# Two output biases as TensorE products, and new priorities for the order of the work

### What does this kernel compute?

```python
x = ln(x + attn_L(x))          # L: 16 heads of 8, relative positions; ends in  ctx @ Wo.T + bo
x = ln(x + retention_R(x, c))  # R: decay mask, context c
x = ln(x + ffn_F(x))           # F: block FP4 quantisation of rows and hidden values
x = ln(x + attn_A(x))          # A: 64 heads of one element, causal
x = ln(x + attn_X(c, c, x))    # X: 16 heads, window and mask;       ends in  out @ Wo.T + bo
y = ln1(x + attn_M(x))         # M: 16 heads;                        ends in  o @ wo.T + bo
x = ln(x + ln2(y + moe_E(y)))  # E: 8 experts of 256
```

### What was edited?

The bias of L and X is now added as M's already was: behind the output product TensorE adds ones by the bias row to the same sum, and GpSimd's additions to the rows are gone with their signal. In the setup the bias of L is prepared as one row and no longer spread over 128 rows, and X needs no preparation. The scheduler's constants are all new, a constant for each engine, stage and kind (`KIND`) is added to the rank, and the cost it assumes for the transfer of the rows in A is 11.3 instead of 8.5 us.

```diff
-SKEW = 30
-HASTE = [-103.3, -120.8, -39.5, -115.1, -788.6, -170.5, 319.2]
-EARLY = [[-828.5, 188.8, -615.4, -58, -155.1, -129.9, -90.6, -121.8],
...
+SKEW = 37.8
+HASTE = [-84, -75.7, -48.4, -97.4, -919, -310, 422.2]
+EARLY = [[-826.8, 94.1, -444.3, -56.7, -133.7, -113.3, -110.2, -179.6],
...
+KIND = {('DMA', 'setup', 'w0'): -106.1, ('DMA', 'setup', 'w1'): -25.3, ('DMA', 'setup', 'raw'): 3.5, ('DMA', 'setup', 'x'): -38.9,
...
-    for i, x in enumerate("MLX"):
-        a = add("PE", "setup", "bo", i, 0.5 if i == 1 else 0.25, w1 if i == 1 else second, takes=[("T", ("setup", "bo", i))])
+    for i, x in enumerate("ML"):
+        a = add("PE", "setup", "bo", i, 0.25, w1 if i == 1 else second, takes=[("T", ("setup", "bo", i))])
...
-            qk = add("PE", s, "qk", j, {"L": 3.05, "X": 1.06, "M": 1.06}[s], q, kx, *(first_score if s == "L" else []),
+            qk = add("PE", s, "qk", j, {"L": 2.95, "X": 1.08, "M": 1.08}[s], q, kx, *(first_score if s == "L" else []),
...
-            if s != "M":
-                biased[s, j] = [add("POOL", s, "xb", j, 0.5, ("PE", s, "xT", j), *biased[s])]
-            out(s, j, 0.54 if s == "M" else 0.3, n, until_o=True)
+            out(s, j, 0.54, n, until_o=True)
...
-        sent = add("SP", "A", "rows", p, 8.5, kst, d2, *([("PE", "A", "dots", 16 * (p - 1) - 1)] if p > 1 else []),
+        sent = add("SP", "A", "rows", p, 11.3, kst, d2, *([("PE", "A", "dots", 16 * (p - 1) - 1)] if p > 1 else []),
...
-            rank[n] = SKEW * pair + (HASTE[at] + EARLY[at][int(pair)] if at >= 0 else 0.0) - way[n]
+            rank[n] = SKEW * pair + (HASTE[at] + EARLY[at][int(pair)] if at >= 0 else 0.0) + KIND.get(n[0:3], 0.0) - way[n]
...
-                        last = mm(o[:, 0:D], lhsT=x, rhs=w(wnames[s][3]), start=True, stop=s != "M")
-                        if s == "M":
-                            for due in T.taken(pe, ("setup", "bo", 0)):
+                        if s != "X":
+                            for due in T.taken(pe, ("setup", "bo", int(s == "L"))):
                                 pe.wait_ge(*due)
-                            last = mm(o[:, 0:D], lhsT=w("ones"), rhs=w("M_bo"), start=False, stop=True)
+                        mm(o[:, 0:D], lhsT=x, rhs=w(wnames[s][3]), start=True, stop=False)
+                        last = mm(o[:, 0:D], lhsT=w("ones"), rhs=w(wnames[s][4]), start=False, stop=True)
...
-                elif k == "xb":
-
-                    if s == "L":
-                        pool.wait_ge(x_loaded[i // 2], 16)
-                    for due in T.filled(pool, (s, "xT", i)):
-                        pool.wait_ge(*due)
-                    for due in T.taken(pool, ("setup", "bo", 1 if s == "L" else 2)):
-                        pool.wait_ge(*due)
-                    nc.gpsimd.tensor_tensor(X[:, i, :], X[:, i, :], w(wnames[s][4]), ALU.add).then_inc(sigs["biased"].next(step), 1)
...
-                    if s in "LX":
-                        for due in sigs["biased"].due(dve, (s, "xb", i)):
-                            dve.wait_ge(*due)
+                    if s == "L":
+                        dve.wait_ge(x_loaded[i // 2], 16)
```

More of the change, by code:

```diff
@@ L66 @@
 COUNTS = {"dots": 0.47, "apv": 1.5, "pv": 1.5, "tr": 0.9}
-SKEW = 30
-HASTE = [-103.3, -120.8, -39.5, -115.1, -788.6, -170.5, 319.2]
-EARLY = [[-828.5, 188.8, -615.4, -58, -155.1, -129.9, -90.6, -121.8],
[6 rows of a table removed]
+SKEW = 37.8
+HASTE = [-84, -75.7, -48.4, -97.4, -919, -310, 422.2]
+EARLY = [[-826.8, 94.1, -444.3, -56.7, -133.7, -113.3, -110.2, -179.6],
[6 rows of a table added]
+KIND = {('DMA', 'setup', 'w0'): -106.1, ('DMA', 'setup', 'w1'): -25.3, ('DMA', 'setup', 'raw'): 3.5, ('DMA', 'setup', 'x'): -38.9,
+        ('SP', 'setup', 'second'): 69.6, ('DMA', 'setup', 'second'): -10.8, ('SP', 'setup', 'experts'): -51.5, ('DMA', 'setup', 'experts'): 57.4,
+        ('DVE', 'setup', 'mb'): 15.9, ('PE', 'setup', 'bo'): 35.8, ('DVE', 'setup', 'bo'): -13, ('SP', 'R', 'ctx'): -59.1,
+        ('DMA', 'R', 'ctx'): -35.1, ('SP', 'X', 'mask'): -34, ('DMA', 'X', 'mask'): 35.4, ('SP', 'E', 'out'): -18.9,
+        ('DMA', 'E', 'out'): -19.1, ('PE', 'setup', 'rel'): -81.3, ('ACT', 'setup', 'rel'): -41.1, ('PE', 'setup', 'pos'): -47.3,
+        ('DVE', 'setup', 'pos'): 6.3, ('DVE', 'setup', 'wq'): -20.1, ('PE', 'setup', 'wT'): -22.9, ('ACT', 'setup', 'wT'): -8.1,
[36 rows of a table added]
 def columns(fields):
@@ L227, in out @@
             until("O", (s, j), ("PE", s, "oT", j))
-        a = add("PE", s, "oP", j, cost, t, *(biased[s] if s == "M" else []), takes=[("T", (s, "oP", j)), ("RES", (s, j))])
+        a = add("PE", s, "oP", j, cost, t, *biased.get(s, []), takes=[("T", (s, "oP", j)), ("RES", (s, j))])
         until("OT", (s, j), a)
-        normal(s, j, 0.8, a, *biased.get((s, j), []), final=1.8 if s == "M" else 0.85)
+        normal(s, j, 0.8, a, final=1.8 if s == "M" else 0.85)
         until("T", (s, "oP", j), ("DVE", s, "oP", j))
@@ L735, in build @@
         signal("probs_ready", "ACT", "ex")
-        signal("biased", "POOL", "xb")
         signal("var_ready", "DVE", "oP", ("E", "y"))
@@ L880, in fill @@
                     elif k == "bo":
-                        if i != 1:
+                        if i == 0:
                             pe.wait_ge(loaded2, 16)
[L883 to L889, removed]
+                        last = mm(o[0:1, 0:D], lhsT=w("bvc" if i else "M_bvc"), rhs=w("WoT" if i else "M_oT"), start=True, stop=True)
                     else:
@@ L1403, in do @@
                     elif k == "bo":
-                        if i:
-                            v.tensor_copy(w("bo" if i == 1 else "X_bo"), o[:, 0:D]).then_inc(T.free_of(step), 1)
-                        else:
+                        if i == 0:
                             dve.wait_ge(loaded2, 16)
-                            row = w("M_bo", 1)
-                            v.tensor_tensor(row, o[0:1, 0:D], row, ALU.add).then_inc(T.free_of(step), 1)
+                        row = w("bo" if i else "M_bo", 1)
+                        v.tensor_tensor(row, o[0:1, 0:D], row, ALU.add).then_inc(T.free_of(step), 1)
                     elif k == "pos":
```

### What does the profiler show before the change?

How to read it: one execution, slowest core, us unless ns; L and a number is a source line. 1 busy time by engine, 2 the same in 40 slices (tenths; PEclk the granted TensorE clock), 3 DMA queues, 4 the chain that set the end, 5 groups by cost and what they waited for, 6 DMA issues and landing times.

```text
span 949.3 us, 22721 instructions
## 1 busy us (share of the span) xinstructions
PE 841.2 (89%) x8633; PEld 611.6 (64%) x8633; DVE 661.4 (70%) x1659; ACT 685.9 (72%) x1949; POOL 260.9 (27%) x513
## 2 busy tenths in 40 slices
PE   7997988998886984898799899999988999989996
PEld 6996657996664643555467655574555567757875
DVE  5866746668799768767889967654796377774642
ACT  4666969667866653787777678798888988885842
POOL 0200100002154243243122546242224124133232
PEclk9999999999997896899799999999999999999999
DMA  3000000000200322020000202210001100000000
GB/s 116 1 1 1 2 1 2 1 1 1 78 24 9 57 83 52 8 47 1 8 1 6 48 6 56 48 44 8 2 7 29 21 1 2 7 8 1 7 7 11
DMA packets 27594, 19.37 MB, mean 20 GB/s; under 512 B 17344, under 2 KB 25664, under 8 KB 27232
## 3 DMA queue, kind: packets, MB, share of 16 engines
q1 hardware_dynamic: 27488, 17.93, 7.8%
HBM read 12.94 MB, written 5.18 MB: 19 GB/s over the span
## 4 chain that ended last, share of the span: by engine, by line
PE 52%; DVE 20%; ACT 19%; issue 4%; DMA 2%; SPq 2%; POOL 2%; POOLq 0%; DVEq 0%; ACTq 0%
PE ps_T L952 12%; ACT scores L1222 10%; PE ps_T L1144 5%; PE ps_T L979 4%; ACT scores L1246 4%; DVE least L1493 4%; PE ps_T L1111 4%; PE ps_T L988 4%; DVE scores L1484 4%; PE ps_T L971 4%; PE ps_T L1156 3%; ACT weightsT L1226 2%; PE ps_T L968 2%; PE ps_T L1089 2%; PE ps_T L1096 1%
## 5 line engine op out<-in xcount | busy, mean ns | idle before, releaser
L1288 POOL TENSOR_TENSOR statistics<-statistics,epsilon 128x1 f32<-128x1 f32 x128 | 25.8, 202 | 515.3 <-DVE statistics L1386 515.3
L1222 ACT ACTIVATE scores<-scores,least 128x128 f32<-128x128 f32 x512 | 154.0, 392 | 14.2 <-DVE least L1493 14.0
L979 PE MATMUL ps_T<-weights,scores 128*128 128x128 f32 x768 | 122.0, 299 | 33.9 <-ACT scores L1222 15.0
L1246 ACT ACTIVATE scores<-ps_T 128x512 f32<-128x512 f32 x256 | 134.8, 624 | 21.7 <-PE ps_T L1096 20.9
L979 PEld LDWEIGHTS ps_T<-weights,scores 128*128 128x128 f32 x768 | 92.2, 152 | 59.9 <-issue 23.6
L1226 ACT COPY weightsT<-ps_T 128x512 f32<-128x512 f32 x192 | 102.9, 613 | 12.9 <-PE ps_T L979 12.0
L1212 ACT COPY positions<-ps_T 128x512 f32<-128x512 f32 x128 | 74.6, 589 | 40.5 <-PE ps_T L952 40.5
L1484 DVE TENSOR_TENSOR scores<-ps_T,positions 128x512 f32<-128x512 f32 x128 | 79.7, 679 | 7.2 <-PE ps_T L971 7.1
L1144 PE MATMUL ps_T<-xT,positions 128*128 128x256 f32 x256 | 76.4, 396 | 2.5 <-ACT positions L1254 1.2
L1493 DVE TENSOR_REDUCE least<-scores 128x4 f32<-128x512 f32 x128 | 78.6, 674 | 0.0
L1289 POOL TENSOR_TENSOR statistics<-statistics,minus_half 128x1 f32<-128x1 f32 x128 | 73.0, 570 | 10.0
(11 more groups left out here) (223 smaller groups left out, 1670.8 us busy)
## 6 DMA issues: line engine op xcount, KB each, us to landing
positions<-k_rows SPq DMA_DIRECT2D x32, 72.0 KB
positions<-q_rows SPq DMA_DIRECT2D x32, 72.0 KB
positions<-in_experts SPq DMA_DIRECT2D x1, 2048.0 KB, 9.8
q_rows<-positions SPq DMA_DIRECT2D x8, 192.0 KB, 2.4
positions<-in_weights SPq DMA_DIRECT2D x1, 1271.5 KB, 6.8
x<-in_x SPq DMA_DIRECT2D x8, 128.0 KB, 4.6
positions<-in_mask SPq DMA_DIRECT2D x8, 128.0 KB, 2.2
positions<-in_ctx SPq DMA_DIRECT2D x8, 128.0 KB, 3.9
```

What stands on the lines that cost most here:

```text
L979: last = pe.transpose(o[:, S * n:S * n + S], Sb[:, slot["S", (s, "qk", (i, b))], S * n:S * n + S], ident)
L1222: ins = A(dst[:, S * x:S * x + S], src[:, S * x:S * x + S], ACT.Exp, scale=-1.0, bias=least[:, n, x:x + 1])
L1246: ins = A(Sb[:, slot["S", step], :], o[:], ACT.Exp)
```

### How long did it take before?

| | before |
|---|---|
| median of three executions | 954.12 us |
| the profiled execution: its own time, its span | 951.12 us, 949.3 us |
| TensorE products, busy | 841.2 us, 89% of the span |
| ScalarE, VectorE, GpSimd busy | 685.9, 661.4, 260.9 us |
| mean granted TensorE clock | 0.955 of full speed |

### What happened to the run time?

Change in run time: -0.7%.

The median fell from 953.61 us (16 executions) to 947.1 us (16 executions, 942.35 to 948.92): the ratio is 0.993, with a 95% interval from 0.9905 to 0.9955. Measured again beside the last of the experiments, the kernel after took 0.9907 (0.9866 to 0.9948) of the kernel before. So the change gains about 6.5 us, some half of the 12 us forecast, inside the range. The ratios leave out disturbed executions, the medians hold all, so the two can differ by some tenths of a per cent.

A forecast was written before the change was run, and what follows sets the result against it. TensorE was taken to bound the kernel. The terms, 12 us for added products less 15, 4 and 5 us from the new order, sum to -12 us, from 954 to 942 us, with a range of 924 to 962 us.

The forecast's parts named there:

- TensorE bounds the kernel: Where the change acts, TensorE is the limit: busy for 841.2 of 949.3 us, idle for 108 us.
- GpSimd's additions are off the path: In L, GpSimd's additions are 10.0 us of busy time on an engine busy for 27%, not in the way.
- the added products cost 12 us: 32 more bias products on TensorE are 12.4 us, up to 17.6 us; by itself this part costs 12 us.
- the order gains 24 us: The new order cuts TensorE's many small waits: 15 us at 300 to 400 us, 4 transfer, 5 start and end.
- The largest part, 15 us: The stretch from 300 to 400 us, busy for 78.1 us, comes up to the 93% of 800 to 900 us.
- The start and the end, put at 5 us: The start and the last 49.3 us, of which 10.5 us are idle, give perhaps 5 us.
- 4 us come from the transfer of the rows in A: TensorE's 5.2 us of waits for the rows' transfer in A, now scheduled as longer, give perhaps 4 us.
- the new order might only move the idle time: Strongest counter-case: TensorE is already as full as dependences allow and the added products remain, 966 us; no chance of its own.

The follow-up runs named there:

- the last of the experiments: Four bias products per item instead of one in L and X: on the kernel after 954.13 us (0.9989 of before), in the old order 965.64 us (1.0104).

### Why was the prediction right, and where its terms were wrong?

The main cause of the measured gain is the new order. With the new order alone, GpSimd still adding the biases, the kernel took 0.995 of the time before (0.9912 to 0.9987); with the bias by TensorE alone, in the old order, 1.0029 (0.9989 to 1.0068); both together 0.993 (0.9905 to 0.9955).

- **That TensorE bounds the kernel, and that GpSimd's additions are off the path: right for the old order.** With the additions left out there and nothing in their place, the kernel took 0.9981 of the time before, with an interval that holds 1 (0.9933 to 1.0028).

- **That the added products cost 12 us: wrong by size, and the first term that failed.** The prediction took the price from the busy time of M's 16 products, 6.2 us, which counts each as 0.39 us. But neighbouring products overlap: the bias product starts 0.22 us after the product before it, so 32 occupy about 7 us. And the time rises by less still. Four products per item instead of one, 96 more, moved the kernel from 947.17 to 954.13 us on one chip, 2.3 us for 32. In these runs the mean granted clock rose as well, from 0.941 to 0.955 up to 0.962 to 0.967. Brought to one clock by the line that the executions themselves draw (6.5 us for 0.01), the price is 4 to 6 us for 32, close to what they occupy. So the products do take TensorE's time, and with four per item a higher clock gives back about half of it or more (an estimate). For the one product of the change that is not shown: in the new order the kernel took 0.993 with it and 0.9929 without any bias, at mean clocks of 0.948 to 0.950 and 0.942 that overlap from execution to execution; in the old order 1.0029 and 0.9981, some 4.6 us (not resolved by the intervals), at nearly the same clock (0.949 and 0.948).

- **That the order gains 24 us: wrong by size, the other term.** It gains about 5 us by the ratio with the additions on GpSimd (0.995), and 6 to 10 us at equal clock. The largest part, 15 us, assumed that the stretch from 300 to 400 us comes up to a busy share of 93%. It rose from 78.1 to 85.3 us, but 400 to 500 us fell from 90.1 to 88.4, its clock from 0.93 to 0.86, and 500 to 600 us fell from 90.3 to 87.8. From 300 to 600 us together TensorE is busy for 258.6 us before and 261.5 us after: the weak stretch was mostly moved on rather than mended. Busy time was won elsewhere, at 100 to 200 us and at 800 to 900 us (the stretch that had served as the goal), at clocks of 0.98 to 1.00. In four profiles of the old order TensorE is busy there for 91.6 to 93.1 and 92.7 to 93.4 us, in six of the new one for 96.9 to 97.6 and 97.5 to 97.9 us, whatever the form of the bias: some 10 us less idle time. The start and the end, put at 5 us, gave under 2: the first 100 us are idle for 12.1 us before and 11.2 after, the last stretch for 10.5 and 9.9. The products were priced too high and the order's gain too high, the two errors have opposite signs in the sum, and so it came out near by luck.

- **That 4 us come from the transfer of the rows in A: about right, by an estimate.** TensorE's wait of 5.2 us for it is gone after the change. With seven of eight transfers left out, the old order became some 3 us faster at equal clock and the new one not at all. As timed they took 0.9993 (0.9954 to 1.0031) and 0.9881 (0.9832 to 0.9929) of before: the transfer is not the whole of the order's gain, and its own part is not resolved.

- **That the new order might only move the idle time: it did not.** TensorE's idle time is 108.1 us before and 95.5 us with the new order and GpSimd's additions; with one product per item it is 102.5 us in the old order and 92.4 us in the new, with four 99.6 and 89.0 us. So 10 to 13 us less go with the order and not with the form of the bias. The listed waits of TensorE's products in the profiles before and after, summed by what ended them (issue: nothing that the profile shows):

| us | ScalarE | VectorE | DMA | GpSimd | issue |
|---|---|---|---|---|---|
| before | 42.2 | 33.8 | 11.8 | 4.0 | 3.2 |
| after | 38.8 | 35.6 | 3.5 | 0.0 | 0.4 |

The waits for DMA fell most, by 8.3 us, of which the rows are 5.2 us; no profile of the new order has a wait for them. Smaller waits for a load of weights or the context, 3.0 us before and none after, come and go from profile to profile (up to 1.8 us in others of the new order), and no run took them out. The rest is spread over many waits, and the largest single ones are other ones: 6.5 us for VectorE's scores before, 5.8 us for VectorE's positions after.

- **What stays open.** How the gain of the order beyond the transfer, 3 us or more at equal clock, divides among these waits. Nor is it shown which of the order's three changes (the new constants, the constants by kind, the new cost of the transfer) brought it: each of them makes the scheduler choose anew throughout, and undoing one was not tried.

### What carries over to other kernels?

The busy time of a group of short products is no price for adding more of them: read the distance from one start to the next in the timeline, and the time of a chain of several against that of one. In a kernel whose granted clock is below full in some stretch, look at the clock of each execution beside its time before two medians are compared; here a line through time and clock brought the standard deviation of 28 executions of the kernel before from 4.2 us down to 1.4 us. Where a change alters a part and the order at once, test the part with the order frozen.

### What did the runs show of the hardware?

The spread of one kernel's executions on one chip goes largely with TensorE's clock: 28 executions of the kernel before go from 945.28 us at a mean clock of 0.956 to 959.18 us at 0.938, along a line of 6.6 us for 0.01, which leaves a standard deviation of 1.4 of 4.2 us. A mean of 0.01 less, with levels of full and half speed, is 2% of the span at half speed, some 19 us of 950, in which a busy TensorE would lose 9.5 us (an estimate); the measured 6.6 us is less, which would fit a TensorE that is not always busy at the lower level; no run tests that.

Added work made TensorE's clock better: 96 products that the kernel doesn't need raised the mean clock from about 0.948 to 0.964 and cost 7.0 us, though they occupy 96 x 0.22 = 21 us. With two levels these means are 98 us of the span at half speed without them and 68 us with them; 30 us less at half speed give a busy TensorE back 15 us, which leaves 6 us of the 21 (an estimate from the listed spans and clocks).
